# A mixture of experts around attention: W1's last row loaded apart, nine pads spread over tiles, gathers two steps ahead, an earlier table for the second stage

## What was changed

W1 is loaded whole in 128 partitions, its last row apart and directly behind x; b1 then overwrites partition 127 once that load has landed. Half of the spreading of the last row stands ahead of the first router work. Each expert's pad goes between two tile loads, from tile 2 (first stage) and tile 4 (second stage) on; the last expert has two pads instead of eight, and the table's row is held below a bound. Gathers run into four buffers, in the space of xn, one step earlier than before. The second stage has a first table over 15 batches, made in the last attention step, and a second one behind its tile 1.

```diff
-    PHASES = (tuple(W[0] * TOPK * (g + 1) // SH - E + 1 for g in range(UNITS[0] - 1)) + (TILES,), (TILES,))
+    PHASES = (tuple(W[0] * TOPK * (g + 1) // SH - E + 1 for g in range(UNITS[0] - 1)) + (TILES,), (W[1] * TOPK * (UNITS[1] - 1) // SH - E + 1, TILES))
-    PAD_AT, TABLE_AT, REACHED_AT = 10, {0: 2, 4: 3}, 32
+    PAD_AT, TABLE_AT, REACHED_AT = (2, 4), ({0: 2, 4: 3}, {1: 1}), 32
...
-        yg = sb("yg", [P, 2, TOPK, UT, D])
+        b2f = sb("b2f", [2, E, D])
+        YG = 4
+        OWN = 2 * W[1] * TOPK * DW
+        yg = xn[:, :, :, :].rearrange("p n k c -> p (n k c)")[:, OWN:OWN + YG * TOPK * UT * D].rearrange(
+            "p (u k t d) -> p u k t d", u=YG, k=TOPK, t=UT)
...
-        def pad(sp, ffn):
+        def pad(sp, ffn, e):
...
-            for e in range(E):
-                n = 1 if e < E - 1 else E
-                for k in range(n):
-                    sp.dma_start(to[bass.ds(starts[e] + k * SLOT_T, SLOT_T), :].rearrange("(s p) d -> p s d", p=P),
-                                 no_token[:, e, :, 0:width]).then_inc(padded, 16)
+            for k in range(1 if e < E - 1 else 2):
+                sp.dma_start(to[bass.ds(start + k * SLOT_T, SLOT_T), :].rearrange("(s p) d -> p s d", p=P),
+                             no_token[:, e, :, 0:width]).then_inc(padded, 16)
...
+            sp.dma_start(w1_last[0:1, :, :], W1[:, D - 1:D, :].rearrange("e o h -> o e h")).then_inc(last_loaded, 16)
...
-            sp.dma_start(w1f[0:D - 1, :, :], W1[:, 0:D - 1, :].rearrange("e d h -> d e h")).then_inc(w1_loaded, 16)
-            sp.dma_start(w1f[D - 1:D, :, :], b1[None, :, :]).then_inc(w1_loaded, 16)
-            sp.dma_start(w1_last[0:1, :, :], W1[:, D - 1:D, :].rearrange("e o h -> o e h")).then_inc(last_loaded, 16)
+            sp.dma_start(w1f[:, :, :], W1.rearrange("e d h -> d e h")).then_inc(w1_loaded, 16)
...
+            sp.wait_ge(w1_loaded, 16)
+            sp.dma_start(w1f[D - 1:D, :, :], b1[None, :, :]).then_inc(b1_loaded, 16)
...
+            def pad_between(ffn, t):
+                e = t - PAD_AT[ffn]
+                if 0 <= e < E:
+                    if e == 0:
+                        sp.wait_ge(ends_done, ffn + 1)
+                    pad(sp, ffn, e)
...
             for t in range(TILES):
-                if t == PAD_AT:
-                    sp.wait_ge(ends_done, 1)
-                    pad(sp, 0)
                 next_load(0, t + AHEAD)
+                pad_between(0, t)
                 store_rows(t)
             for t in range(TILES):
                 next_load(1, t)
+                pad_between(1, t)
...
-                if fetch:
-                    gather(i + 2, par(i, odd))
+                if 0 < i + 3 < B:
+                    gather(i + 3)
...
+            gather(0)
             batches(pool, attention_step)
...
+                if i == B + 1:
+                    count_tiles(1, 0)
+                    tile_table(1, 0)
                 if middle:
                     softmax_in(i)
...
             batches(dve, attention_step)
-            count_tiles(1, 0)
+            count_tiles(1, 1)
             end_of_rows(1)
-            tile_table(1, 0)
             expert_tiles(1)
...
                 pe.wait_ge(table_done, tables_by(ffn, 0))
+                pe.wait_ge(slot_done, BASE[ffn] + UNITS[ffn])
...
+            for e in range(E // 2):
+                spread_last(e)
             for m in range(UNITS[0]):
                 route_t(0, m, m % 2)
                 route_l(0, m, m % 2, logits(m))
                 if m == 0:
-                    for e in range(E):
+                    for e in range(E // 2, E):
                         spread_last(e)
```

More of the change, by code:

```diff
@@ L115, in macaron_kernel @@
         y_at_i = sb("y_at_i", [P, TOPK, NT], I32)
+        run_last = sb("run_last", [1, 1])
         run_add, run, run_i = sb("run_add", [1, TILES]), sb("run", [1, TILES]), sb("run_i", [1, TILES], I32)
@@ L179, in macaron_kernel @@
         probT = w1f_flat[:, HG * NQ * 2 * QB:2 * HG * NQ * 2 * QB].rearrange("p (n a q) -> p n a q", a=2, q=QB)
-        b2f = yg[0:2, :, :, :, :].rearrange("p u k t d -> p (u k t d)").rearrange("p (e d) -> p e d", d=D)
         picked = prob[:, 0:TOPK * NT * E // (2 * QB), :].rearrange("p n (t e) -> p (n t) e", e=E)
@@ L211, in macaron_kernel @@
         last_loaded, last_full, last_spread = sem("last_loaded"), sem("last_full"), sem("last_spread")
+        b1_loaded = sem("b1_loaded")
         w1_less, wh_done, wl_done = sem("w1_less"), sem("wh_done"), sem("wl_done")
@@ L229, in macaron_kernel @@
         y_full, y_done = sem("y_full"), sem("y_done")
-        fetched, add_chain, added = [sem(f"fetched{u}") for u in range(2)], sem("add_chain"), sem("added")
+        fetched, add_chain, added = [sem(f"fetched{u}") for u in range(YG)], sem("add_chain"), sem("added")
         tagged, centred = sem("tagged"), sem("centred")
@@ L337, in rows_in @@
             return (xs, DW) if ffn else (x1, D)
-        def pad(sp, ffn):
-            starts = nc.values_load_multi_w_load_instructions(
-                pad_row[0:1, :], engines=(mybir.EngineType.SP,), min_val=0, max_val=E * REGION - SLOT_T)[1]
+        def pad(sp, ffn, e):
+            start = nc.values_load_multi_w_load_instructions(
+                pad_row[0:1, e:e + 1], engines=(mybir.EngineType.SP,), min_val=0, max_val=E * REGION - SLOT_T)[1][0]
             to, width = rows_in(ffn)
-            for e in range(E):
-                n = 1 if e < E - 1 else E
-                for k in range(n):
-                    sp.dma_start(to[bass.ds(starts[e] + k * SLOT_T, SLOT_T), :].rearrange("(s p) d -> p s d", p=P),
-                                 no_token[:, e, :, 0:width]).then_inc(padded, 16)
+            for k in range(1 if e < E - 1 else 2):
+                sp.dma_start(to[bass.ds(start + k * SLOT_T, SLOT_T), :].rearrange("(s p) d -> p s d", p=P),
+                             no_token[:, e, :, 0:width]).then_inc(padded, 16)
         @block.sync
@@ L396, in phase_ready @@
                         else:
+                            n = UNITS[1] - len(PHASES[1]) + p + 1
                             for u in range(2):
-                                sp.wait_ge(scattered[u], scattered_by(UNITS[1] + u, u))
+                                sp.wait_ge(scattered[u], scattered_by(n + (n + u) % 2, u))
                         if top == TILES:
-                            sp.wait_ge(padded, 16 * (2 * E - 1) * (ffn + 1))
+                            sp.wait_ge(padded, 16 * (E + 1) * (ffn + 1))
+            def pad_between(ffn, t):
[4 more added lines that the diff above has]
+                    pad(sp, ffn, e)
             def next_load(ffn, t):
                 if t < TILES:
-                    if ffn == 1 and t == 0:
-                        sp.wait_ge(ends_done, 2)
-                        pad(sp, 1)
                     phase_ready(ffn, t)
@@ L516, in less_last_row @@
             def less_last_row():
-                pool.wait_ge(w1_loaded, 16 * 2)
+                pool.wait_ge(w1_loaded, 16)
                 for e in range(E):
@@ L625, in scatter, with gather @@
                         ).then_inc(scattered[u] if ffn else group_scattered[m], 16)
-            def gather(m, u):
-                wait_some(pool, added, m - 1)
+            def gather(m):
+                u = m % YG
+                wait_some(pool, added, m - YG + 1)
                 for k in range(TOPK):
@@ L703, in high_weights @@
                 for e in experts:
+                    if e == 0:
+                        act.wait_ge(b1_loaded, 16)
                     act.wait_ge(w1_less, e + 1)
@@ L848, in _ @@
             act.wait_ge(const_done, N_CONSTS)
+            spread_last(range(E // 2))
             route_x(0, 0, 0)
-            spread_last(range(E))
+            spread_last(range(E // 2, E))
             route_e(0, 0, 0)
@@ L1119, in tile_table @@
             def tile_table(ffn, p):
-                k = [(ffn * N_PHASES + p) * TABLE_LINKS]
+                k = [(ffn * N_PHASES + p) * TABLE_LINKS + ffn]
                 def link(ins):
@@ L1160, in tile_table @@
                                      run_add[:, first:TILES], ALU.add))
-                if ffn == 1:
+                if top == TILES:
+                    link(V.tensor_scalar(run_last[:, :], tops[0:1, ffn, p + 1, E - 1:E], float(E), E - 1.0, ALU.mult,
+                                         ALU.add))
+                if ffn == 1 and top == TILES:
                     V.scalar_tensor_tensor(out=t_off[:, :], in0=row_at[:, :], scalar=edge[:, at + E:at + E + 1],
@@ L1164, in tile_table @@
                 settle()
-                link(V.tensor_copy(run_i[:, first:top], run[:, first:top]))
+                link(V.tensor_copy(run_i[:, first:top], run[:, first:top]) if top < TILES else
+                     V.tensor_scalar(run_i[:, first:top], run[:, first:top], run_last[:, 0:1], None, ALU.min))
                 settle()
@@ L1170, in tile_table @@
                                 ).then_inc(table_done, 1)
```

(14 more changed lines are left out.)

## The program it belongs to

```python
def moe(x, Wr, br, W1, b1, W2, b2):          # 8 experts, hidden 512, top 2
    logits = x @ Wr + br
    top_vals, top_idx = jax.lax.top_k(logits, 2)
    gate = softmax(where(chosen, logits, -inf))
    h = relu(einsum('td,edh->teh', x, W1) + b1)
    y = einsum('teh,ehd->ted', h, W2) + b2
    return einsum('ted,te->td', y, gate)

x = x + 0.5 * moe(layernorm(x))
x = x + attention(layernorm(x))              # 16 heads of 8, |i-j| <= 16, token 0 global
x = x + 0.5 * moe(layernorm(x))
```

## Where the time went without the edit

| | |
|---|---|
| median of 3 runs | 925.44 us (924.46 to 927.26) |
| profiled execution | 924.76 us, span 923.0 us |
| busy: TensorE, VectorE, ScalarE, GpSimd | 585.1, 597.1, 314.6, 428.2 us |
| first TensorE work | 17.80 us |
| stages: first tiles, attention, second tiles, end | from about 174, 315, 766 and 890 us |
| TensorE's granted clock, 430 to 545 us and 545 to 710 us | 0.93 and 0.85 |
| core's memory traffic over the span | 54 GB/s |

### One profiled run, no edit

The page is one execution under the profiler, slowest core; times in us unless marked ns, Lnnn a source line. Parts: engine busy times, 40 slices in busy tenths (PEclk is TensorE's granted clock), DMA queues, the critical chain, the costliest instruction groups (busy, mean ns, idle before and its releaser), DMA issues.

```text
span 923.0 us, 25861 instructions
## 1 busy us (share of the span) xinstructions
PE 585.1 (63%) x9812; PEld 486.6 (53%) x9828; DVE 597.1 (65%) x1901; ACT 314.6 (34%) x763; POOL 428.2 (46%) x643
## 2 busy tenths in 40 slices
PE   2000653485999547777776778777776209999930
PEld 2000252384999435565655656565665207999930
DVE  7200067883677436788888888878887526888744
ACT  1000232242455223444444444444442104555510
POOL 8000477878000122366666566565645313666640
PEclk9999999998999877888999988888887658999975
DMA  3001211244233100000000000000000062333337
GB/s 104 26 26 60 72 46 58 66 127 138 76 90 86 50 13 14 14 25 23 27 26 25 22 25 26 25 23 22 24 16 26 12 110 65 88 89 87 90 98 205
DMA packets 68678, 51.69 MB, mean 56 GB/s; under 512 B 7662, under 2 KB 62190, under 8 KB 68560
## 3 DMA queue, kind: packets, MB, share of 16 engines
q1 hardware_dynamic: 59921, 32.27, 13.3%
q0 software_dynamic: 8640, 17.78, 6.1%
HBM read 25.28 MB, written 24.74 MB: 54 GB/s over the span
## 4 chain that ended last, share of the span: by engine, by line
PE 35%; DVE 29%; SPq 11%; DMA 8%; POOL 8%; issue 7%; ACT 1%; POOLq 0%; DVEq 0%
SPq L360 8%; POOL yg L633 5%; DMA yg<-expert_rows,y_at_i 5%; PE psum L1533 4%; PE psum L1555 4%; PE psum L1535 4%; PE psum L1534 4%; PE psum L1554 4%; PE psum L1556 4%; DVE krow L977 3%; PE psum L1463 3%; DVE mx L954 3%; DVE w1f L960 3%; DVE w1f L999 2%; DVE xres L1241 2%
## 5 line engine op out<-in xcount | busy, mean ns | idle before, releaser
L1187 DVE SCALAR_TENSOR_TENSOR rl<-psum,rh 128x512 f16<-128x512 f32 x156 | 104.9, 690 | 40.6 <-ACT rh L830 35.6
L1555 PE MATMUL psum<-w2l,rh 128*128 x624 | 116.5, 220 | 0.0
L1556 PE MATMUL psum<-w2h,rl 128*128 x624 | 116.5, 220 | 0.0
L1554 PE MATMUL psum<-w2h,rh 128*128 x624 | 114.2, 220 | 0.0
L830 ACT ACTIVATE rh<-psum 128x512 f16<-128x512 f32 x156 | 93.2, 597 | 48.4 <-PE psum L1535 44.2
L680 POOL DMA_INDIRECT result_rows<-ysb,y_row x78 | 75.5, 968 | 71.0 <-DVE ysb L1201 58.5
L1533 PE MATMUL psum<-gh,w1h 128*128 128x256 f16 x312 | 88.1, 282 | 13.0 <-DVE gl L1182 11.5
L1534 PE MATMUL psum<-gl,w1h 128*128 128x256 f16 x312 | 87.8, 282 | 0.0
L1535 PE MATMUL psum<-gh,w1l 128*128 128x256 f16 x312 | 87.7, 281 | 0.0
L622 POOL DMA_INDIRECT dispatch_rows<-xn,slot_i x64 | 64.2, 1003 | 38.8 <-ACT xn L816 20.4
L622 POOL DMA_INDIRECT first_rows<-xn,slot_i x64 | 70.8, 1106 | 20.9 <-issue 18.6
(11 more groups left out here) (244 smaller groups left out, 1543.3 us busy)
## 6 DMA issues: line engine op xcount, KB each, us to landing
xg<-dispatch_rows SPq DMA_DIRECT2D x39, 130.0 KB
xg<-first_rows SPq DMA_DIRECT2D x39, 128.0 KB
expert_rows<-ysb SPq DMA_DIRECT2D x39, 128.0 KB
xn<-result_rows SPq DMA_DIRECT2D x32, 128.0 KB, 2.8
xres<-in_L_attn_x_dram SPq DMA_DIRECT2D x4, 512.0 KB, 6.2
out_dram<-xres SPq DMA_DIRECT2D x4, 512.0 KB, 3.5
w1f<-in_L_ffn_W_dram SPq DMA_DIRECT2D x1, 2032.0 KB
dispatch_rows<-no_token SPq DMA_DIRECT2D x15, 130.0 KB, 5.2
```

The source lines that it names most:

```text
L1187: nc.vector.scalar_tensor_tensor(out=rl[:, u, 2 * h:2 * h + 2, :].rearrange("p j s -> p (j s)"), in0=z[2 * u + h], scalar=0.0, in1=rh[:, u ...
L1554: nc.tensor.matmul(o, rh[:, u, j, a], wh, start=False, stop=False)
L1555: nc.tensor.matmul(o, rh[:, u, j, a], wl, start=False, stop=False)
L1556: last = nc.tensor.matmul(o, rl[:, u, j, a], wh, start=False, stop=(j == HC - 1))
```

## Measured

The edit saved 16.1% of the run time.

The changed kernel takes 776.06 us (median; 773.92 to 777.33) against 924.95 us for the kernel before on the same chip: a ratio of 0.839, 95% interval 0.8356 to 0.8424. The profiled execution has a span of 775.6 us against 923.0 us.

What follows compares the result with a forecast made beforehand. The prediction took the kernel as a sequence of stages with different limits, the head standing behind SyncE's queue. Its terms gave 925.4 - 73 - 11 - 32 - 23 = 786 us, 770 to 805 in 8 of 10 cases.

Steps and rivals of the forecast that it cites:

- The head: Ahead of the first tiles: last row issued behind x and W1 in 128 rows start routing near 40 us; 73 us.
- The pads of the first stage: Between the first stage's result and the next tile's load: spreading nine pads over the tiles removes about 11 us.
- Attention: Attention loop: gathers a step earlier end VectorE's 41.0 us of waits, but GpSimd becomes nearly as long; 32 us taken.
- The 2.3 us: Attention steps: GpSimd's slack per step, from 11.6 us in 5 steps, taken as all the room it had.
- The start of the second stage: First table ready a step early, tiles loaded when attention ends; table adds about 4 us, mostly in idle time; 23 us.

## Review

### Why the prediction was nearly right, and where a term was off

The main cause of the measured outcome is the number of rows in one load. With W1 cut into 126 rows and one, and nothing else changed, the kernel before went from 927.25 to 850.52 us; with the changed kernel's W1 put back to 127 rows, it took 836.53 us, 59 us more. In 127 rows the load ran at 26 GB/s, at 0.07 of the sixteen DMA engines' time, and held the next issue of its queue for 74.71 us; in 128 rows it landed in 8.4 us. The Trainium skill, "DMA: Bandwidth & Descriptors", section "Why a DMA increments its semaphore by 16 and not by 1", says that a DMA runs on the largest number of engines up to 16 that divides the size of the outermost dimension of both its sides, here the rows, which makes one for 127, fourteen for 126 and sixteen for 128. For 127 and 128 the traces agree (a share of 0.07 against 0.90); with 126 rows the share was 0.89 with the start of W2 in the same stretch, which does not tell fourteen from sixteen.

The second cause is the lead of the gathers. With each gather issued one step later, the changed kernel took 824.33 us, 46 us more.

**The head** (all that stands ahead of the first tiles). The prediction took 73 us from it; it gave 73.6 us. It credited the last row issued early and the half of its spreading moved ahead of the router along with the cut of W1. That part of the reason was wrong: with the old order and W1 cut into 126 rows and one, the head was 2.6 us shorter still, 86.99 against 89.55 us. The gain was the load's, and it was luck that the wrong part did not move the number.

**The pads of the first stage.** Predicted 11 us, measured 11.7 us between the end of the head and the last store of the stage. No run took this part alone; the 15 pads in a block, 8.68 us of issue, are gone from the chain of waits.

**Attention.** This is the term that was mis-sized. The prediction took 32 us out of 41.0 us of waiting for gathered rows, because GpSimd, with 2.3 us of slack a step, would become nearly as long as VectorE. The loop became 45.5 us shorter: the 41.0 us went whole, and the wait before VectorE's maximum over the scores of token 0 fell from 6.9 to 2.5 us. The 2.3 us were one wait of GpSimd's only, that for VectorE's scale. Over the loop it did fall, as was foreseen, from 56.0 us in 18 waits to 10.0 us in 7. But GpSimd also waits for VectorE's key rows in every step, and that wait, 54.7 us in 16 before and 50.8 us after, some 3.2 us a step, was not counted. So GpSimd still had to wait for VectorE in every step of the new length. Nor does VectorE wait for GpSimd's normalising at once. TensorE and ScalarE stand between, and they had been waiting too: TensorE's wait for the normalised rows fell from 73.3 to 30.2 us. In a step after, GpSimd begins to normalise at 376.99 us, 0.17 us after the scale is ready, and VectorE goes straight on with its own 2.37 us maximum. An engine that has lost one of its waits is not yet on the critical path. How much more GpSimd could take was not found: work added to it stretched VectorE's own products.

**The start of the second stage.** Predicted 23 us, measured 20.5 us at the first up product. With one table, and nine pads ahead of the loads, the kernel took 788.96 us, 11.7 us more, and its first up product came 16.0 us later, so the early table and the places of the pads that go with it were worth most of it. That the table would fall mostly into an idle stretch was right: it takes VectorE 5.0 us, and the last batch's logits are begun 9.25 us after the last sum of attention, against 8.13 us before. What the prediction left out is that the second table behind tile 1 and a slower pace of the tiles give back 4.4 us: 35 tiles take 112.2 us against 107.5 us before, and 108.2 us without the early table. The table alone makes two tiles stand 4.4 us apart (625.72 and 630.11 us) where 3.07 us was usual before, 1.3 us; why the pace behind it is slower too, 3.17 us a tile, was not found.

Sum: 73.6 + 11.7 + 45.5 + 20.5 - 4.4 + 0.5 = 147.4 us, against 139 us predicted. The forecast was 786 us, the measurement 776.06 us. Nearly all of the difference is the 13.5 us too little for attention less the 4.4 us given back; with the 2.5 us too much for the start of the second stage, the errors partly cancel.

### What to carry to other kernels

Look at the row count of every large load: 127 rows, a prime count, made this load some nine times as slow (the next issue held for 74.7 us, against 8.4 us from issue to landing) and held everything issued behind it in the same queue, so load a whole 128 rows and overwrite the odd one afterwards, or cut it into 126 and one. When a chain contains "issue, then a transfer" once per loop step, move the issue a whole step ahead; what comes back is the full wait, as long as the engine that issues does not itself hold up the one that bounds the loop. Before taking something off a gain for an engine that loses its slack, add up all of its waits for the engine that bounds the loop, not one, and follow who waits for it next, and when.

### What the runs showed of the hardware that was not expected

- The issue that is held is the one behind the slow load: SyncE's queue took 0.25 us to issue W1 in 127 rows, and the next issue, 16 KB of b1 or in another run W2, then stood for 74.71 and 75.94 us. In the changed kernel, behind W1 in 128 rows and W2, the issue of Wq stood for 10.97 us.
- VectorE's small products of two operands stretch while GpSimd runs a product: from 0.16 to 0.63 and 0.74 us in attention with work added to GpSimd, and in the head of the changed kernel from some 0.2 us to 1.02, 1.29, 1.26 and 1.17 us while GpSimd subtracts the last row from W1 (1.26 us each). The maximum over scores kept its 1.22 us beside GpSimd's normalising. The Trainium skill, "SBUF — State Buffer", section "Who interferes with whom", says that a VectorE instruction with two inputs in SBUF and a GpSimd instruction that reads SBUF exclude each other. The traces agree: in the head one small product stretched to each of four of GpSimd's, with the added work three to two of them.
- Nine pads, with a register load ahead of each expert's, were issued in 8.95 us, 1.0 us each; in the kernel before, fifteen whose register loads all stood ahead of them took 8.68 us, 0.6 us each, behind some 2.7 us of loads.
